# Causal rows scaled after the projection, late pieces ahead of the maxima, and products of ones during the first loads

## The diff under test

There are four parts. (1) In D the probabilities stay unscaled: TensorE transposes them after the exponential (exp_done), each head is projected into the PSUM bank alone, and VectorE multiplies the four tiles by rdenom and adds them to x (d_add, four instructions a head). GpSimd's scaling is gone in D, and the reciprocals of a head are one instruction of four columns. (2) In D the lo part of the queries is computed by GpSimd (split_q) and no longer by VectorE. (3) In X all late pieces of VectorE stand ahead of the maxima; before, only those in U_READERS did. (4) GpSimd fills a 128x512 bf16 tile with ones, and TensorE multiplies it 22 times into PSUM bank 7 before its first wait for a load.

```diff
@@ -90,15 +91,14 @@
     4: [("keys", "X", 1)], 5: [("limits",)], 6: [("E_kv",)], 7: [("X_bias",)], 13: [("F_main",)],
     8: [("x_add", "X", 0)], 9: [("stats", "F", 0)], 10: [("hat", "F", 0)], 11: [("turnx", "F", 0)],
     12: [("split", "F", 0), ("F_gate", 0)], 14: [("F_split", 0, 0)], 15: [("F_split", 0, 1)]}
-U_READERS = {"tokens", "E_kv", "X_bias", "F_gate"}
 X_FILL = [[("hidden", 0)], [("hidden", 1)], [("chunk", 0)], [("chunk", 1)], [("chunk", 2)]]
 F_ITEMS = [
     ("x_add", "X", 1), ("stats", "F", 1), ("chunk", 3), ("hat", "F", 1), ("chunk", 4), ("turnx", "F", 1),
     ("chunk", 5), ("split", "F", 1), ("F_gate", 1), *chunks(6, 10), ("F_split", 1, 0), ("chunk", 10),
     ("F_split", 1, 1), ("chunk", 11), ("F_out", 0), ("chunk", 12), ("stats", "D", 0), ("chunk", 13), ("hat", "D", 0),
     ("chunk", 14), ("turnx", "D", 0), ("chunk", 15), ("split", "D", 0), ("chunk", 16), ("keys", "D", 0),
-    ("chunk", 17), ("values", 0), ("queries", 16), ("chunk", 18), ("q_lo", 16), ("chunk", 19), ("queries", 17), ("chunk", 20),
-    ("q_lo", 17), ("chunk", 21), ("scores", 16, 0), ("chunk", 22), ("scores", 16, 1), ("chunk", 23), ("scores", 16, 2), ("scores", 16, 3)]
+    ("chunk", 17), ("values", 0), ("queries", 16), ("chunk", 18), ("chunk", 19), ("queries", 17), ("chunk", 20), ("chunk", 21),
+    ("scores", 16, 0), ("chunk", 22), ("scores", 16, 1), ("chunk", 23), ("scores", 16, 2), ("scores", 16, 3)]
 late_d = late_chain(0)
 D_LATE = {
     16: [[("F_out", 1)], [], []], 17: [[("stats", "D", 1)], [], []], 18: [[("hat", "D", 1)], [], []],
@@ -345,7 +352,7 @@
 
             def sum_groups(self):
 
-                return [(0, 1), (1, 2), (2, 3), (3, 4)] if self.kind == "X" else [(0, 1), (1, 2), (2, 4)]
+                return [(0, 1), (1, 2), (2, 3), (3, 4)] if self.kind == "X" else [(0, NT)]
 
             def sum_group0(self):
                 return sum(len(Head(g).sum_groups()) for g in range(self.g))
@@ -428,6 +435,7 @@
         @block.gpsimd
         def _(pool):
             g = nc.gpsimd
+            g.memset(warm[:], 1.0).then_inc(warm_ready, 1)
             g.memset(minus_half[:], -0.5).then_inc(fills, 1)
             g.memset(m_lp[:], 0.0).then_inc(fills, 1)
             pool.wait_ge(fills, 1)
@@ -476,12 +484,16 @@
                 pool.wait_ge(w_hi_s, gh + 1)
                 g.tensor_tensor(w_lo[hd.p][:], hd.weights(), w_hi[hd.p][:], ALU.subtract).then_inc(w_ready, 1)
 
+            def split_q(gh):
+
+                p = gh % 2
+                pool.wait_ge(q_hi_s, gh + 1)
+                g.tensor_tensor(q_lo[p][:], q_full[p][:], q_hi[p][:], ALU.subtract).then_inc(q_ready, 1)
+
             def normalise(gh, j):
                 hd, i = Head(gh), ORDER[j]
-                part = [first <= j < end for first, end in hd.sum_groups()].index(True)
-                pool.wait_ge(rdenom_ready, hd.sum_group0() + part + 1)
-                n = S + C if hd.kind == "X" else hd.keys(i)
-                g.tensor_scalar(probs[hd.p][:, i, 0:n], probs[hd.p][:, i, 0:n], rdenom[:, hd.p, i:i + 1], 1.0,
+                pool.wait_ge(rdenom_ready, hd.sum_group0() + j + 1)
+                g.tensor_scalar(probs[hd.p][:, i, 0:S + C], probs[hd.p][:, i, 0:S + C], rdenom[:, hd.p, i:i + 1], 1.0,
                                 ALU.mult, ALU.mult).then_inc(probs_ready, 1)
 
             def split_hi(w1, slot):
@@ -581,26 +593,20 @@
                         normalise(gh + 1, j)
 
             def f_queries(gh):
+                split_q(gh)
                 if gh == HEADS:
                     split_w(HEADS + 2)
 
             do["queries"] = f_queries
-            do["scores"] = normalise
             follow(do, F_ITEMS)
             for gh in range(HEADS, 2 * HEADS):
-                more = gh + 1 < 2 * HEADS
                 start, middle, end = D_LATE.get(gh, [[], [], []])
                 if gh + 3 < 2 * HEADS:
                     split_w(gh + 3)
                 follow(do, start)
-                if more:
-                    normalise(gh + 1, 0)
-                if more:
-                    normalise(gh + 1, 1)
+                if gh + 2 < 2 * HEADS:
+                    split_q(gh + 2)
                 follow(do, middle)
-                if more:
-                    normalise(gh + 1, 2)
-                    normalise(gh + 1, 3)
                 follow(do, end)
                 m_split(gh - HEADS)
 
@@ -1042,11 +1048,29 @@
 
             def x_add(kind, b):
 
+                if kind == "D":
+                    return d_add(HEADS + H * (b + 1) - 1)
                 bias, _ = W_OF[kind]
-                dve.wait_ge(o_mm, (HEADS if kind == "D" else 0) + H * (b + 1))
+                dve.wait_ge(o_mm, H * (b + 1))
                 dve.wait_ge(x_written[b], bias)
-                v.tensor_tensor(x[b][:], tiled(bank[X_W if kind == "X" else D_W_BANK]), x[b][:],
-                                ALU.add).then_inc(x_written[b], 1)
+                v.tensor_tensor(x[b][:], tiled(bank[X_W]), x[b][:], ALU.add).then_inc(x_written[b], 1)
+
+            def d_add(gh):
+
+                hd = Head(gh)
+                dve.wait_ge(o_mm, gh + 1)
+                dve.wait_ge(rdenom_ready, hd.sum_group0() + 1)
+                if hd.h == 0:
+                    dve.wait_ge(x_written[hd.b], W_F)
+                else:
+                    dve.wait_ge(d_added, gh - HEADS)
+                for i in range(NT):
+                    last = v.scalar_tensor_tensor(x[hd.b][:, i, :], tile_of(D_W_BANK, i), rdenom[:, hd.p, i:i + 1],
+                                                  x[hd.b][:, i, :], ALU.mult, ALU.add)
+                last.then_inc(d_added, 1)
+                if hd.h == H - 1:
+                    dve.wait_ge(d_added, gh - HEADS + 1)
+                    v.tensor_copy(d_done[:, hd.b:hd.b + 1], x[hd.b][:, 0, 0:1]).then_inc(x_written[hd.b], 1)
 
             def m_b2(b):
 
@@ -1065,12 +1089,6 @@
                 dve.wait_ge(q_ready, gh - 1)
                 v.scalar_tensor_tensor(q_full[hd.p][:], bank[D_R], col("D_bq", 1, hd.h), const("peT", S), ALU.add,
                                        ALU.add).then_inc(q_first, 1)
-
-            def d_query_lo(gh):
-
-                p = gh % 2
-                dve.wait_ge(q_hi_s, gh + 1)
-                v.tensor_tensor(q_lo[p][:], q_full[p][:], q_hi[p][:], ALU.subtract).then_inc(q_ready, 1)
 
             def max_scores(gh, j):
                 hd, i = Head(gh), ORDER[j]
@@ -1240,12 +1260,10 @@
                 more = gh + 1 < HEADS
                 x_turned_lo(gh, 0)
                 x_turned_lo(gh, 1)
-                late = X_LATE.get(gh, [])
-                follow(do, [item for item in late if item[0] in U_READERS])
+                follow(do, X_LATE.get(gh, []))
                 if more:
                     max_scores(gh + 1, 0)
                     max_scores(gh + 1, 1)
-                follow(do, [item for item in late if item[0] not in U_READERS])
                 x_turned_lo(gh, 2)
                 if more:
                     reciprocals(gh + 1, 0)
@@ -1263,13 +1281,10 @@
 
             def d_scores(gh, j):
                 max_scores(gh, j)
-                if j == 1:
+                if j == NT - 1:
                     reciprocals(gh, 0)
-                    reciprocals(gh, 1)
-                elif j == NT - 1:
-                    reciprocals(gh, 2)
-
-            do["queries"], do["q_lo"] = d_query, d_query_lo
+
+            do["queries"] = d_query
             do["scores"] = d_scores
             follow(do, F_ITEMS)
             for gh in range(HEADS, 2 * HEADS):
@@ -1280,21 +1295,19 @@
                     max_scores(gh + 1, 0)
                 follow(do, start)
                 if more:
-                    reciprocals(gh + 1, 0)
                     max_scores(gh + 1, 1)
                 if gh + 2 < 2 * HEADS:
                     d_query(gh + 2)
                 d_turned(gh, 3)
                 if more:
-                    reciprocals(gh + 1, 1)
                     max_scores(gh + 1, 2)
                 follow(do, middle)
                 if more:
                     max_scores(gh + 1, 3)
-                if gh + 2 < 2 * HEADS:
-                    d_query_lo(gh + 2)
+                if gh % H:
+                    d_add(gh - 1)
                 if more:
-                    reciprocals(gh + 1, 2)
+                    reciprocals(gh + 1, 0)
                 follow(do, end)
 
 
@@ -1552,7 +1562,7 @@
             def d_turn(gh, k):
                 hd = Head(gh)
                 c = hd.chunk(k)
-                pe.wait_ge(probs_ready, gh * NT + k + 1)
+                pe.wait_ge(exp_done, gh * NT + k + 1)
                 n = 2 * (gh - HEADS) + k // 2
                 if n:
                     pe.wait_ge(pT_dve if k % 2 else pT_act, n)
@@ -1576,11 +1586,14 @@
                 hd = Head(gh)
                 bk, w = (X_W, X_V) if hd.kind == "X" else (D_W_BANK, D_Wo)
                 pe.wait_ge(u_ready, gh + 1)
-                if hd.h == 0 and hd.b:
```

(26 more changed lines are left out.)

## The program it belongs to

```python
x = x + L0_attn(layernorm(x))                   # A
x = x + L0_xattn(ctx, layernorm(x))             # X: 8 heads, keys = 512 tokens + 77 context rows
x = x + L0_ffn(layernorm(x))                    # F
# D: 8 heads of width 128, one shared key and value
q = q + pe; k = k + pe
scores = einsum('bhqd,bkd->bhqk', q, k) * scale
scores = where(causal, scores, finfo.min)
probs = softmax(scores)
attn = einsum('bhqk,bkd->bhqd', probs, v)
x = x + transpose(attn).reshape(B, T, 8 * 128) @ Wo
x = x + L1_xattn(...)                           # E
x = x + L1_ffn(layernorm(x))                    # M
```

## Where the time went without the edit

| | |
|---|---|
| time, median of 3 | 523.4 us |
| profiled execution: time, span | 524.01 us, 522.2 us |
| busy: TensorE (PE), its weight loads (PEld), VectorE (DVE), ScalarE (ACT), GpSimd (POOL) | 488.9, 416.7, 305.7, 283.0, 174.3 us |
| from 285 to 400 us (D): PE, DVE, ACT, POOL busy of 115 us | 112.12, 83.57, 64.34, 64.99 us |
| probs scaled by POOL, L484 | 128 times, 82.8 us |
| DVE L1309, multiply-add of a 128x128 tile of PSUM into x | 64 times, 18.0 us busy (0.28 us each), mean 344 ns |
| DVE L1073, q_lo, 290 to 400 us | 13 times, 8.9 us busy (0.68 us each) |
| PE granted clock | 1.00 from 0 to 460 us |
| chain that ended last | PE 78%, DVE 12%, ACT 4%, POOL 2% of the span |

### One profiled run, no edit

The page is one execution under the profiler, slowest core; times in us unless marked ns, Lnnn a source line. Parts: engine busy times, 40 slices in busy tenths (PEclk is TensorE's granted clock), DMA queues, the critical chain, the costliest instruction groups (busy, mean ns, idle before and its releaser), DMA issues.

```text
span 522.2 us, 8988 instructions
## 1 busy us (share of the span) xinstructions
PE 488.9 (94%) x3156; PEld 416.7 (80%) x3156; DVE 305.7 (59%) x861; ACT 283.0 (54%) x599; POOL 174.3 (33%) x274
## 2 busy tenths in 40 slices
PE   3999998989999899998899999999999899999997
PEld 2787887878888788888787877877767789998996
DVE  4377766776677677743445767676687232643111
ACT  1356565655565666665436565555545456474442
POOL 4133432333533235531503664565564010200000
PEclk9999999999999999999999999999999999999999
DMA  8900000000000003000800000000000000000000
GB/s 221 310 10 1 1 2 1 1 1 2 0 1 1 2 6 87 0 1 13 241 2 0 21 8 16 20 21 21 1 22 2 0 1 2 0 1 21 1 1 21
DMA packets 17585, 14.17 MB, mean 27 GB/s; under 512 B 2915, under 2 KB 14469, under 8 KB 17541
## 3 DMA queue, kind: packets, MB, share of 16 engines
q1 hardware_dynamic: 17541, 13.60, 9.2%
HBM read 13.07 MB, written 0.52 MB: 26 GB/s over the span
## 4 chain that ended last, share of the span: by engine, by line
PE 78%; DVE 12%; ACT 4%; issue 3%; POOL 2%; DMA 1%; DVEq 0%; ACTq 0%; POOLq 0%
PE psum L1325 68%; PE psum L1514 6%; PE psum L1560 3%; DVE neg_max L1082 2%; PE psum L1339 1%; DVE pT_lo L1103 1%; DVE xhat L878 1%; ACT h_full L644 1%; DVE bn L867 1%; POOL rstd L444 1%; ACT L644 1%; DMA x<-x_dram 1%; ACT e_p L669 0%; DVE mv L871 0%; POOL probs L484 0%
## 5 line engine op out<-in xcount | busy, mean ns | idle before, releaser
L484 POOL TENSOR_SCALAR probs<-probs,rdenom 128x589 f32<-128x589 f32 (+4 forms) x128 | 82.8, 651 | 153.7 <-DVE rdenom L1097 153.4
L763 ACT ACTIVATE probs<-psum,neg_max 128x592 f32<-128x592 f32 (+4 forms) x128 | 82.2, 642 | 85.7 <-DVE neg_max L1082 85.5
L1082 DVE TENSOR_REDUCE neg_max<-psum 128x1 f32<-128x592 f32 (+4 forms) x128 | 80.1, 626 | 45.2 <-PE psum L1325 44.9
L1325 PE MATMUL psum<-k_hi,q_hi 128*128 128x296 f32 (+1 forms) x192 | 70.2, 366 | 2.8 <-DVE q_lo L1073 1.9
L644 ACT ACTIVATE h_full<-psum,M_b 128x512 f32<-128x512 f32 x64 | 43.7, 689 | 45.3 <-PE psum L1325 44.5
L1103 DVE TENSOR_TENSOR pT_lo<-psum,pT_hi 128x512 fp32r<-128x512 f32 (+1 forms) x80 | 53.0, 680 | 21.7 <-ACT pT_hi L772 21.7
L1325 PEld LDWEIGHTS psum<-M_w,h_full 128*128 128x128 f32 x512 | 62.1, 192 | 2.7
L1325 PE MATMUL psum<-M_w,h_full 128*128 128x128 f32 x512 | 62.3, 275 | 0.0
L1325 PE MATMUL psum<-k_hi,q_lo 128*128 128x296 f32 (+1 forms) x192 | 58.7, 305 | 0.0
L1325 PE MATMUL psum<-k_lo,q_hi 128*128 128x296 f32 (+1 forms) x192 | 58.6, 305 | 0.0
L1325 PE MATMUL psum<-z_hi,w_hi 128*128 128x512 f32 x120 | 56.0, 466 | 0.9 <-ACT h_full L644 0.8
(11 more groups left out here) (238 smaller groups left out, 906.1 us busy)
## 6 DMA issues: line engine op xcount, KB each, us to landing
M_w<-M_w_dram SPq DMA_DIRECT2D x8, 256.0 KB, 2.7
F_W1e<-F_W1e_dram SPq DMA_DIRECT2D x4, 256.0 KB, 2.8
F_W2e<-F_W2e_dram SPq DMA_DIRECT2D x4, 256.0 KB, 3.0
x<-x_dram SPq DMA_DIRECT2D x2, 256.0 KB, 3.1
X_WqT<-X_WqT_dram SPq DMA_DIRECT2D x1, 512.0 KB, 7.4
X_WkT<-X_WkvT_dram SPq DMA_DIRECT2D x1, 512.0 KB, 8.9
X_WvT<-X_WkvT_dram SPq DMA_DIRECT2D x1, 512.0 KB, 5.2
X_Wo<-X_Wo_dram SPq DMA_DIRECT2D x1, 512.0 KB, 6.4
```

What stands on the lines that cost most here:

```text
L484: g.tensor_scalar(probs[hd.p][:, i, 0:n], probs[hd.p][:, i, 0:n], rdenom[:, hd.p, i:i + 1], 1.0, ALU.mult, ALU.mult).then_inc(probs_ready, 1)
L763: a.activation(dst, src, ACT.Exp, bias=neg_max[:, hd.p, i:i + 1], accum_out=sums[:, hd.p, i:i + 1]).then_inc(exp_done, 1)
L1082: v.tensor_reduce(neg_max[:, hd.p, i:i + 1], scores, axes, ALU.max, negate=True).then_inc(max_ready, 1)
L1325: return nc.tensor.matmul(out, lhsT, rhs, start=start, stop=stop, skip_group_check=True)
```

## Expected

TensorE was taken to bound the kernel almost everywhere, busy 488.9 of 522.2 us. Sum: 523.4 - 2 - 1.5 - 5 = 514.9 us, put at 515.5 us for VectorE in the way; range 509 to 521.5 us.

## Timing with the edit

Run time went down by 1.5%.

The changed kernel takes 515.56 us, the median of 4 runs (515.0 to 517.1); beside it the kernel before took 523.83 us (4 runs, 522.63 to 524.7). The ratio is 0.9848 with a 95% interval of 0.9819 to 0.9878: 8.3 us or 1.5% faster. The profiled execution took 515.47 us with a span of 513.7 us.

A forecast was written before the change was run, and what follows sets the result against it.

The forecast's parts named there:

- VectorE in the way: Whole kernel: VectorE now and then in the way moves the summed 514.9 us to a forecast of 515.5 us.
- First loads: First stage: ones products bring the clock rise forward, shortening transposes, keys and queries by about 3 us, 2 counted.
- Cross-attention: Cross-attention: late VectorE pieces ahead of the maxima fill its wait for first scores; TensorE waits 5.9 us, 1.5 counted.
- Causal attention: Causal attention: weight loads idle 9.0 us (transposes) and 6.2 us (scores) lose division and q_lo waits; 5 us counted.
- VectorE has room: Causal attention: VectorE, busy 83.6 of 115 us, can take 64 additions (18 us), giving up 16 q_lo (11 us).
- The way to a slower end: Ones stay at half speed, delaying first transposes to 11 us, and causal heads lose 0.3 us each: about 528 us; slower 0.06.

## Looking back

### Why the prediction was right in its sum, and where its terms missed

**The measured outcome.** The kernel went from 523.8 to 515.6 us by three separate gains: 1.5 to 2.5 us in the first stage (without the products of ones it took 518.0 us), 3.5 us from the order of VectorE's pieces in cross-attention (with the old order put back it took 519.1 us), and about 2 us in causal attention (with the causal part left as before it took 517.2 us). The largest is the new order. The prediction of 515.5 us had the terms 2, 1.5 and 5 us, less 0.6 us for VectorE in the way. The term of cross-attention was too small by 2 and that of causal attention too large by 3, and the sum came out by luck, because these two misses cancel.

**First loads: right.** It was said that the first transposes, keys and queries run at 1.2 GHz, that the products of ones bring the rise forward, and that 2 of 3 us are won. It was also said that the ones end between 6 and 11 us; they ended at 9.02. They delayed the transposes by 1.08 us (7.78 to 8.86), and everything from the transposes to the queries' end became shorter: from 7.78 to 15.95 us before, from 8.86 to 13.48 us after, 8.17 against 4.62 us. That is 3.55 - 1.08 = 2.5 us in that pair of traces; the kernel without ones lost 2.5 us by its times. The Trainium skill, "TensorE: Matmul & The Clock Gate", section "What's actually happening", says that the array's clock stands at 1.2 GHz until activity opens the gate, and that the number of slow products varies between runs of one kernel. The traces agree: 14 products came 0.43 us apart before the pace doubled in the changed kernel's execution, and 8 in that of a kernel whose only difference is 17 products of ones in place of 22.

**Cross-attention: the mechanism was right, the size was off.** It was said that late pieces would fill VectorE's wait for the first scores, of which 1.5 us were counted. That wait fell from 22.5 to 16.2 us; 3.3 us were won between the first and the last result, and 0.4 us in the first head, from ScalarE's table load ahead of the first exponential to its copy of uT (36.74 to 57.08 us before, 34.26 to 54.16 after). The wait for pT_lo (the lo part of the transposed probabilities), 5.3 us in eight places of this stretch, vanished wholly, and 1.8 us came back as waits for the gate's logits and for the exponentials. The wait was worth about two thirds of its length here (3.7 of 5.9 us), not a quarter: this is what the term had too small. With the old order put back alone the stretch took 178.27 us, against 178.29 before and 175.02 after.

**Causal attention: this step failed.** The prediction took the idle time of weight loads, 9.0 us before the transposes and 6.2 us before the scores, for time that TensorE lost, and counted 5 of 15 us, where 2.2 came. Idle time of the weight loader isn't that: the loads of the transposes stood idle as long after (8.9 us) as before (9.1), and TensorE's matmuls ran on meanwhile. The chain of waits shows it for an ordinary head (start, length, what); before:

```profile
284.99 2.40 PE psum L1325 x12
287.39 0.33 PE psum L1560 x3
287.72 2.01 PE psum L1325 x14
289.73 0.33 PE psum L1560 x3
290.06 1.78 PE psum L1325 x9
291.84 0.44 PE psum L1560 x4
292.27 2.39 PE psum L1325 x12
```

and after:

```profile
285.91 2.40 PE psum L1338 x12
288.31 0.33 PE psum L1570 x3
288.64 1.94 PE psum L1338 x14
290.58 0.33 PE psum L1570 x3
290.90 1.79 PE psum L1338 x9
292.69 0.44 PE psum L1570 x4
293.13 2.40 PE psum L1338 x12
```

TensorE follows TensorE without a break, 7.28 us a head before and 7.22 after. Ordinary heads had next to nothing to give: the first seven steps from one causal result to the next take 53.12 us before and 52.67 after. The other 1.74 us come from the eight later steps, most of which hold long late pieces. There TensorE had waited 1.9 us in three places for q_lo, the lo part of the queries, and that wait is gone. It isn't the whole account: TensorE now waits 0.9 us in two places for VectorE's additions to x and 0.3 us more for uT, and 0.5 us less for pT, so that its waits between the first and the last result fall from 4.2 to 2.9 us. That 1.9 us is near the 2.2 us won is in part chance.

**VectorE has room: true only because of what it gave up.** It was said that VectorE can carry the four additions a head, which multiply the head's projection by the reciprocals and add it to x. They cost it what was said, 16.8 us for 60 of them, 0.28 us each. But with them and q_lo both on VectorE the kernel took 521.4 us, and with q_lo on GpSimd while GpSimd still divides it took 523.25 us (520.5 to 520.9 in the executions whose clock did not fall). Each half alone makes the stretch between the first and the last causal result longer, 126.4 and 126.2 us against 123.0 us with neither, and both together make it shorter, 120.9 us. The two halves are one exchange: GpSimd gives up a division of 0.53 us four times a head and takes a subtraction of 1.27 us, and VectorE gives up 0.68 us and takes 1.12 us. In the trace with both jobs on VectorE 3.4 of the 5.5 us lost against the changed kernel fell in two steps where a VectorE instruction ran long beside GpSimd (1.52 instead of 0.68 us, 4.02 instead of 1.11 us). How much of the loss is this, and how much the longer queue, isn't shown. That the division itself no longer stands ahead of the transposes isn't shown to save anything.

**The way to a slower end** did not come about: the ones reached the faster pace in every trace that had them, and with the whole change no ordinary head grew. The 528 us given for it don't follow from its terms: 3.2 us of delay and 0.3 us in each of 16 heads on top of 523.4 us make 531.4 us, or 529.9 with the 1.5 us of cross-attention taken off. The sum of 515.5 us doesn't use it.

### What to carry to other kernels

Size a gain by the waits of the engine that bounds the stage, and by the step from one head to the next in the chain, not by the idle time of its weight loads: here the waits gave 5.3 and 1.9 us where 3.3 and 2.2 came, and the idle time of the weight loads gave 15 us where 2.2 came. Look too for the waits that will stand in place of the one removed: a third of the 5.3 us came back so. In a stage where one engine is full, put work that is ready ahead of work that must wait for that engine. When work moves between two helper engines, check both queues at the place in the head where they are needed: here a move in one direction alone cost 3.2 to 3.4 us, more than the 2.1 us that the whole exchange brought.

### What the runs showed of the hardware that was not expected

The granted clock fell in the middle of the kernel in three of the eight profiled executions: that of the changed kernel with the old order in cross-attention, that with q_lo back on VectorE, and that of the kernel with q_lo on GpSimd while GpSimd still divides. It always fell in F, the first mixture of experts, while TensorE waited for the layer-normed batch. The windows of the third, with busy time and count of PE, PEld, DVE, ACT and POOL, then the granted clock, DMA share and GB/s:

```profile
254.00:256.00 2.00, 0.00 (x0) 0.00 (x0) 0.58 (x6) 0.00 (x0) 1.21 (x2) 1.00 0.69 192
256.00:258.00 2.00, 1.21 (x5) 1.21 (x6) 0.73 (x3) 0.06 (x1) 0.00 (x0) 0.57 0.02 7
258.00:260.00 2.00, 2.00 (x9) 1.71 (x9) 1.12 (x2) 1.21 (x2) 0.00 (x0) 0.57 0.04 8
260.00:262.00 2.00, 2.00 (x16) 1.86 (x15) 0.00 (x0) 0.69 (x1) 0.00 (x0) 1.00 0.00 0
```

TensorE had waited 3.26 us for xhat, the layer-normed batch; in the other two executions 2.6 and 2.7 us. In the five others the longest such wait was 1.6 to 1.9 us, and the clock stayed at 1.00. From the last X to the first D result the three took 54.4 to 55.1 us, the five 51.95 to 52.24: 2.3 to 3 us more, for a clock near 1.2 GHz for some 4 us and the longer wait before it. What lengthened the wait is in VectorE's timeline, first of the changed kernel, then of the third:

```profile
248.27 0.49 DVE L941 TENSOR_SCALAR F_W2e<-F_W2e,f_g 128x512 f32<-128x512 f32 x1 [0.85 <-DMA F_b2e<-F_b2e_dram]
```

```profile
249.63 1.37 DVE L948 TENSOR_SCALAR F_W2e<-F_W2e,f_g 128x512 f32<-128x512 f32 x1 [1.44 <-DMA F_b2e<-F_b2e_dram]
```

The same scaling started 1.36 us later and took 1.37 us instead of 0.49, and the instruction behind it took 1.36 instead of 0.35 us. The eight traces agree on when this happens. In the three with the long wait GpSimd's pass over the other expert weights (1.04 us) starts together with the scaling, 0.04 to 0.05 us behind it, both released by the same load, and the scaling takes 1.36 or 1.37 us. In the five others this pass starts 0.13 to 1.02 us behind the scaling, released by TensorE, and the scaling takes 0.48 or 0.49 us. Why the load came last in some executions isn't shown.

The mean granted clock of each execution is on record, and it goes with the two groups of times. With q_lo on GpSimd while GpSimd still divides, the four executions at 520.47 to 520.87 us have 0.999 or 1.000 and the six at 523.23 to 524.67 us have 0.992 to 0.997. In the changed kernel it is 515.0 to 515.64 us at 0.999 or 1.000, and 517.1 us at 0.996. The scatter of the kernel before isn't explained so: at 1.000 it took 522.64 to 525.69 us.

It was also not expected that the granted clock reads 1.00 in the first 15 us, while the products of ones there come 0.43 us apart and later 0.21 us apart. So at the start of these executions the pace of equal instructions shows the doubling, and the column doesn't.
